# Fused cross-attention and FFN block: maxima and exponentials ahead of the gate chunk in the drain, six moves per group instead of eight

### Which function is being tuned?

```python
def _L0_xattn_ref(hidden_q, kv_c, Wq, w_kc_q, w_kc_kv, W_qr, W_kr, Wo):   # H = 16
    q_hk = (hidden_q @ Wq.T).reshape(Bv, Sv, H, K)
    q_big = _apply_rope(jnp.einsum('bshk,hkq->bshq', q_hk, w_kc_q), sin_q, cos_q)
    kv_r = _apply_rope(kv_c, sin_k[None], cos_k[None])
    q_r = jnp.einsum('bshq,hqr->bhsr', q_big, W_qr)
    k_r = jnp.einsum('bld,hdr->bhlr', kv_r, W_kr)
    attn = jax.nn.softmax(jnp.einsum('bhsr,bhlr->bhsl', q_r, k_r), axis=-1)
    ctx_c = jnp.einsum('bhsl,bld->bhsd', attn, kv_r)
    ctx_lat = jnp.einsum('bhsd,hkd->bhsk', ctx_c, w_kc_kv)
    return ctx_lat.transpose(0, 2, 1, 3).reshape(Bv, Sv, H * K) @ Wo.T

def _L0_ffn_ref(x, ...):      # HID = 704
    gate = jax.nn.silu(_qlinear(x, wq_gate, s_gate))
    return _qlinear(gate * _qlinear(x, wq_up, s_up), wq_down, s_down)

x = x + _L0_xattn_ref(_layernorm(x), ctx_512, ...)
x = x + _L0_ffn_ref(_layernorm(x), ...)
```

### What does the change do?

The moves of one group become six: per pair, one of 64 partitions and two of 32 in place of four of 32; the columns of one weight are reordered on the host to fit. In the drain, VectorE does the first maxima and the first shift ahead of the first gate chunk; ScalarE does both halves of the exponentials ahead of the first high part, the second tanh and the two copies of x to y; GpSimd scales two blocks of probabilities before its first low part. The scores of the second half wait for an old semaphore of the down product in place of the gate chunk. The first gate and up chunk waits for the high part of its input and takes the two products with the low part last.

```diff
--- before.py
+++ after.py
@@ -56,7 +56,7 @@
 UW = 2 * TILE
 KX = DIM // P
 GROUPS = PAIRS // 2
-MOVES = 8
+MOVES = 6
 BLK = PAIRS * S // P
 HC = -(-HID // P)
 HFULL = HID // P
@@ -378,11 +378,12 @@
 
                 sp.wait_ge(q_summed, UNITS * t + QC * g + 1)
                 for p in range(2):
+                    sp.dma_start(q_short[RB:RB + DC, g % 2, p, :],
+                                 q_mixed[DC * p:DC * p + DC, g % 2, 0, :]).then_inc(q_moved[g % 2], 16)
                     for e in range(2):
-                        for a in range(2):
-                            src, dst = DC * p + RB * e, DC * e + RB * a
-                            sp.dma_start(q_short[dst:dst + RB, g % 2, p, :],
-                                         q_mixed[src:src + RB, g % 2, a, :]).then_inc(q_moved[g % 2], 16)
+                        src, dst = DC * p + RB * e, (P - RB) * e
+                        sp.dma_start(q_short[dst:dst + RB, g % 2, p, :],
+                                     q_mixed[src:src + RB, g % 2, 1, :]).then_inc(q_moved[g % 2], 16)
 
             def body(t, attention, ending, more, queries=True):
                 if queries:
@@ -492,9 +493,9 @@
                     finish(v, 1)
 
             def last(u, v):
-                low_hidden(v, 0)
                 probs(u, 0)
                 probs(u, 1)
+                low_hidden(v, 0)
                 low_hidden(v, 1)
                 probs(u, 2)
                 probs(u, 3)
@@ -747,14 +748,14 @@
             def last(u, v):
                 copy_latent(u, GROUPS - 1)
                 tanh(v, 0)
+                exp_even(u, 0)
+                exp_shifted(0)
+                exp_even(u, 1)
+                exp_shifted(1)
                 high_hidden(v, 0)
+                tanh(v, 1)
                 for s in range(SUBS):
                     begin_y(v, s)
-                exp_even(u, 0)
-                exp_shifted(0)
-                tanh(v, 1)
-                exp_even(u, 1)
-                exp_shifted(1)
                 copy_prob_t(u, 0)
                 copy_prob_t(u, 1)
                 high_hidden(v, 1)
@@ -1034,10 +1035,10 @@
                             low_n(g)
 
             def last(u, v):
-                gate(v, 0)
                 maxima(u, 0)
                 maxima(u, 1)
                 shift(u, 0)
+                gate(v, 0)
                 maxima(u, 2)
                 maxima(u, 3)
                 shift(u, 1)
@@ -1186,12 +1187,14 @@
 
 
 
-            def scores(u, half, ending):
+            def scores(u, half, ending, last=False):
 
                 if half == 0:
                     pe.wait_ge(kvt_ready, u + 1)
                     pe.wait_ge(lat_ready, GROUPS * u + GROUPS)
-                if half == 1 and ending:
+                if half == 1 and last:
+                    pe.wait_ge(d_scaled, SUBS * (u - 1))
+                if half == 1 and ending and not last:
 
                     pe.wait_ge(gate_done, HC * (u - 1) + 1)
                 if half == 1 and peeled(u, 0):
@@ -1253,9 +1256,7 @@
 
             def gate_up(v, j, whole, last=False):
 
-                if j == 0 and last:
-                    pe.wait_ge(x2t_ready, v + 1)
-                if j == 0 and not last:
+                if j == 0:
                     pe.wait_ge(x2t_hi, v + 1)
                 if j == 2 and not last:
                     pe.wait_ge(gate_done, HC * v + 2)
@@ -1266,7 +1267,7 @@
                 parts = [(j * P, 0)] if j == HFULL else [(j * P, 0), (HID + HREST + j * P, TILE)]
                 for at, col in parts:
                     steps = [(k, ws, xs) for k in range(KX) for ws, xs in THREE if not (whole and ws == LO)]
-                    low_behind = j == 0 and col == 0 and not last
+                    low_behind = j == 0 and col == 0
                     if low_behind:
                         steps.sort(key=lambda step: step[2] == LO)
                     for i, (k, ws, xs) in enumerate(steps):
@@ -1359,8 +1360,8 @@
             def last(u, v, whole=False):
                 to_latent(u, GROUPS - 1)
                 gate_up(v, 0, whole, last=True)
-                scores(u, 0, True)
-                scores(u, 1, True)
+                scores(u, 0, True, last=True)
+                scores(u, 1, True, last=True)
                 gate_up(v, 1, whole, last=True)
                 pe.wait_ge(lat_ready, GROUPS * NT)
                 gate_up(v, 2, whole, last=True)
@@ -1448,6 +1449,8 @@
     rope_q = np.stack([mixed, long]).transpose(2, 3, 0, 1, 4)
 
     w_qr_t = np.asarray(L0_xattn_W_qr).transpose(0, 2, 1)[:, :, order].reshape(PAIRS, P, DCQ).transpose(1, 0, 2)
+    turned = np.concatenate([np.arange(2 * DC), 2 * DC + RB + np.arange(RB), 2 * DC + np.arange(RB)])
+    w_qr_t = np.concatenate([w_qr_t[:DC][:, :, turned], w_qr_t[DC:]])
     w_kr_t = np.asarray(L0_xattn_W_kr).transpose(0, 2, 1).reshape(PAIRS, P, DC).transpose(1, 0, 2)
 
     heads = np.arange(H).reshape(GROUPS, 2, 2).transpose(0, 2, 1).reshape(PAIRS, 2)
```

### What did one profiled run look like?

How to read it: one execution, slowest core, us unless ns; L and a number is a source line. 1 busy time by engine, 2 the same in 40 slices (tenths; PEclk the granted TensorE clock), 3 DMA queues, 4 the chain that set the end, 5 groups by cost and what they waited for, 6 DMA issues and landing times.

```text
span 411.6 us, 12270 instructions
## 1 busy us (share of the span) xinstructions
PE 388.8 (94%) x4549; PEld 345.9 (84%) x4549; DVE 295.9 (72%) x661; ACT 205.7 (50%) x781; POOL 223.1 (54%) x224
## 2 busy tenths in 40 slices
PE   7899979999999999999999999999999999987983
PEld 6788668797899999898989989998989998976882
DVE  2568947586868877787778687787778677756662
ACT  2339648513773259413961367324940396128542
POOL 1238657534784358535864568435854486344333
PEclk9999999999999999999999999999999999998998
DMA  8996121102110131002110131002200111020000
GB/s 276 320 281 206 38 77 50 41 18 61 50 30 21 27 90 51 26 26 73 58 32 17 37 89 29 22 26 86 54 26 26 50 57 27 24 68 2 1 28 29
DMA packets 34111, 26.21 MB, mean 64 GB/s; under 512 B 12064, under 2 KB 33440, under 8 KB 34080
## 3 DMA queue, kind: packets, MB, share of 16 engines
q1 hardware_dynamic: 27936, 20.47, 17.2%
q10 hardware_dynamic: 6144, 5.32, 4.6%
HBM read 15.28 MB, written 2.10 MB: 42 GB/s over the span
## 4 chain that ended last, share of the span: by engine, by line
PE 81%; DVE 6%; ACT 3%; issue 3%; DMA 2%; POOL 2%; SPq 1%; POOLq 0%; ACTq 0%; DVEq 0%
PE banks L1152 30%; PE banks L1242 11%; PE banks L1175 10%; PE banks L1275 10%; PE banks L1290 4%; PE banks L1233 4%; PE banks L1206 4%; PE banks L1220 4%; PE banks L1094 2%; DMA wkcq_in<-in_w_kc_q 1%; SPq L384 1%; DVE kvs L844 1%; ACT prob L551 1%; DVE tanh_g L924 1%; DVE qsin L834 1%
## 5 line engine op out<-in xcount | busy, mean ns | idle before, releaser
L1152 PE MATMUL banks<-xt,a_w 128*128 128x256 f32 x1152 | 158.2, 286 | 3.0 <-DVE a_w L943 2.1
L1152 PEld LDWEIGHTS banks<-xt,a_w 128*128 128x128 f32 x1152 | 142.7, 189 | 8.0 <-issue 3.0
L447 POOL TENSOR_TENSOR q_long<-q_long,qsin 128x512 f32<-128x512 f32 x64 | 83.2, 1300 | 96.6 <-DVE qsin L834 96.3
L551 ACT ACTIVATE prob<-banks,rowmax 128x64 f32<-128x64 f32 x224 | 67.6, 355 | 22.4 <-DVE rowmax L862 22.4
L834 DVE TENSOR_TENSOR qsin<-banks,ropeq 128x512 f32<-128x512 f32 x96 | 65.3, 681 | 0.0
L534 ACT ACTIVATE latent<-banks 128x512 f32<-128x512 f32 (+1 forms) x39 | 19.5, 520 | 87.2 <-PE banks L1175 86.8
L833 DVE TENSOR_TENSOR q_long<-banks,ropeq 128x512 f32<-128x512 f32 x64 | 43.9, 686 | 24.4 <-PE banks L1152 24.0
L447 POOL TENSOR_TENSOR q_mixed<-q_mixed,qsin 128x512 f32<-128x512 f32 x32 | 41.0, 1281 | 27.8 <-DVE qsin L834 27.6
L551 ACT ACTIVATION_READ_ACCUMULATOR prob<-banks,rowmax 128x1 f32 x224 | 55.5, 250 | 0.0
L1275 PE MATMUL banks<-x2t,gu_w 128*128 128x256 f32 x352 | 52.0, 291 | 1.8 <-DVE x2t L913 1.8
L1275 PEld LDWEIGHTS banks<-x2t,gu_w 128*128 128x128 f32 x352 | 45.4, 191 | 7.3 <-issue 5.0
(11 more groups left out here) (94 smaller groups left out, 526.4 us busy)
## 6 DMA issues: line engine op xcount, KB each, us to landing
q_short<-q_mixed SPq DMA_DIRECT2D x256, 32.0 KB, 1.9
xn<-in_x SPq DMA_DIRECT2D x8, 256.0 KB, 2.8
wq_in<-in_wq SPq DMA_DIRECT2D x8, 256.0 KB, 6.8
wq_in<-in_wo_t ACTq DMA_DIRECT2D x4, 512.0 KB, 5.5
xres<-in_x SPq DMA_DIRECT2D x8, 256.0 KB, 2.8
out_y<-y SPq DMA_DIRECT2D x16, 128.0 KB, 1.7
wkcq_in<-in_w_kc_q SPq DMA_DIRECT2D x8, 192.0 KB, 7.1
gu_in<-in_gate_up_t ACTq DMA_DIRECT2D x2, 704.0 KB, 8.3
```

Source lines behind the costliest of these rows:

```text
L447: pool.tensor_tensor(q, q, qsin[:, n % 2, :], ALU.add).then_inc(q_summed, 1)
L551: last = act.activation(prob[:, b, cols], s_bank[2 * (b // 2) + g % 2][:, at:at + S], ACT.Exp, bias=rowmax[:, b, g:g + 1], accum_out=rowsu ...
L1152: mm = pe.matmul(q_ps[n % 2][:, half * TILE:(half + 1) * TILE], a_w[:, ws, k, g, kind, half, :], xt[:, xs, k, :], start=(i == 0), stop=(i ...
```

### How long did it take before?

| | before |
|---|---|
| median of 3 runs (lowest, highest) | 411.84 us (410.32, 413.49) |
| the profiled execution: its time, its span | 413.42 us, 411.6 us |
| busy: TensorE, VectorE, GpSimd, ScalarE | 388.8, 295.9, 223.1, 205.7 us |
| TensorE busy in 90 to 360 us | 269.4 of 270 us |
| TensorE busy in 370 to 380 us, granted clock in 375 to 380 us | 6.6 of 10 us, 0.75 |
| share of the last chain on TensorE | 81% |
| a move of q_short, from issue to landing | 1.9 us (256 moves) |

### What happened to the run time?

The kernel needs nearly the same time, 0.42% less.

| | before | after |
|---|---|---|
| median (lowest, highest), 22 runs each, side by side | 413.28 us (410.32, 414.79) | 411.41 us (409.39, 413.75) |
| ratio after to before | | 0.9958, 95% interval 0.9941 to 0.9974 |
| the profiled execution: its time, its span | 413.42, 411.6 us | 409.68, 407.9 us |
| busy: TensorE, VectorE, GpSimd, ScalarE | 388.8, 295.9, 223.1, 205.7 us | 389.2, 295.7, 223.0, 205.7 us |
| TensorE busy, 90 to 360 us | 269.4 us | 269.4 us |

A forecast was written before the change was run, and what follows sets the result against it. TensorE was taken as always busy from about 90 to 360 us, leaving three places to act: -1.25 + 0.5 - 0.3 = about -1.05 us, or 410.8 us, between 408.8 and 412.9 us.

The forecast's parts named there:

- the moves: End of the first tile: six SyncE issues end two 0.63 us steps earlier, within TensorE's 2.4 us wait; 1.25 us off.
- the drain: Drain: maxima before VectorE's gate chunk bring the first sums about 0.55 us later; 0.5 us lost through to the end.
- the last tile: Last tile's first gate and up product: starts before its low part, only two of eight matmuls go ahead; 0.3 us off.
- the later second tanh: Drain, ScalarE: delays the second gate chunk and the bank the fourth gate and up product needs; within the 0.5 us loss.
- The other side of the forecast: Drain held up some 2 us by the second tanh, TensorE's clock falling further, 64-partition moves giving nothing: 413.5 us.

### Why was the prediction right on the outcome, and where its terms were off?

The main cause is the number of issues on the SyncE queue at one place. At the end of the first tile TensorE waited for eight small moves that this queue issues one after the other, 0.63 us from one start to the next. With the six moves alone, and the drain as before, the kernel took 0.9948 of the time of before (0.9918 to 0.9979). With the rest of the change alone, and eight moves, it took 1.0010 (0.9984 to 1.0037). With six moves only in that one group of 32, the whole change's time came back: 0.9953 against 0.9958. And with fourteen moves in that group the kernel before took 1.0111 of its time, with 3.79 us more at the moves, 0.63 us for each added issue.

The forecast was 410.8 us, about 1 us less than 411.84: 1.25 us off for the moves, 0.5 us lost in the drain, 0.3 us off at the last tile. Measured were 411.41 us against 413.28 side by side, 1.7 us less (1.1 to 2.4).

- **The moves: right place, wrong size.** The forecast took two issue steps off, 1.25 us, and counted on all of it. In the traces the products start 0.96 us earlier after the first issue, 5.32 us in place of 6.28. The issues were shortened as forecast: a move of 64 partitions is issued in 0.59 us, like one of 32. What cut the gain was the next wait, 1.4 us for GpSimd's third sum of the same group, which ended only 0.14 us before the products. The forecast bounded its term by the old wait alone and did not ask who ends second. That its 1.25 us lies nearer than 0.96 to what the runs give for the moves (below) is luck, as nothing in its working stands for the rest. It also read eight issues and a landing from the chain; the chain has seven issue steps, and the landing of 1.85 us counts from the start of the eighth, which leaves the term as it is.
- **The drain: right sign, and about the right size up to the transposes.** Putting VectorE's gate chunk behind the first maxima delays the first sums: they come 5.92 us after the scores, 5.52 before. With the gate chunk alone put back in front they come after 5.32 us. So VectorE's list costs 0.60 us there, and the earlier exponentials, for which the forecast counted nothing, give 0.20 back: in the kernel before, the sums had waited for the last of them. The first transposes come 0.40 us later. Up to the second attend (the second product of the probabilities with the context) the loss is 0.76 us in the trace of the change, 0.34 and 0.88 us in two other kernels with the same drain; 0.5 was forecast.
- **The drain: one step of it was wrong.** The forecast said that the later second tanh holds up the fourth gate and up product. In the trace of the change that product begins right behind the transposes and waits for no gate chunk: the one that it needs had ended some 0.3 us before. Only with the gate chunk put back first did it wait, 0.69 us.
- **The drain: TensorE's clock was left out of the sum.** All three kernels with the new drain lose the same 0.40 us up to the first transposes, and differ behind them, with the granted clock. In the kernel before, the clock is at half for some 3 us of the drain (0.50 from 378 to 380 us, 0.78 in the 2 us behind); as long in the kernel with the drain alone changed, which loses 0.34 us in all. In the two that lose 0.76 and 0.88 us it is at half for some 7 us. With the gate chunk first it is low for some 7 us too, but from about 375.5 us on in place of 372.5, so that more work falls into it, and the second attend comes 0.78 us later than in the change although its transposes come 0.61 us earlier.
- **The last tile: right.** The stage from the first projection to the last down products takes 18.57 to 18.61 us in the four kernels that let the first gate and up product start early, and 18.79 to 18.86 us in the four others: 0.2 us, where 0.3 was forecast.

Added up, the terms as the traces show them give some 0.3 to 0.9 us less, depending on the drain's loss, below the measured 1.7. The moves are where the sum falls short: measured by time the six moves alone are worth 2.1 us by the ratio (0.9 to 3.4) and 1.1 us by the medians, and two kernels that differ only in that one group are 2.4 us apart; the trace shows 0.96. The traces offer one reason. In a kernel with only the order of the dimensions changed, the granted clock fell to 0.50 in the wait of 2.3 us for eight moves, and the 24 products behind the wait took 2.84 us in place of 1.53. Of three traces with eight moves there, one shows the fall; of four traces with six moves, where the wait is 1.4 us, none does. The Trainium skill, "TensorE: Matmul & The Clock Gate", section "What's actually happening", tells of a gate that passes half or all of the clock's pulses, so 1.2 or 2.4 GHz. The rows agree: the stretches stand at 0.50 or 1.00, and stretches in which it changes lie between. The mean granted clock of every run is on record too, and it does not settle this. It averages 0.9944 over the runs with six moves alone and 0.9915 over those of the kernel before beside them, which points the same way; but with only the order of the dimensions changed it averages 0.9889 against 0.9914, with eight moves on both sides. How often the fall happens was not measured over many traces, so what part of the missing 1 us is the clock and what part the spread of the runs stays open.

The 3.7 us between the two profiled spans must not be read as the gain. Some 1.4 us of it lies in the weight loads before 34 us: a fold of weights started there at 34.18 us before and at 32.81 us after, and a kernel with eight moves and only the new order started it at 33.11 us. Another 1.7 us lies behind the last down products, where SyncE waited 3.3 us for the last store before and 1.5 us after; it waited 3.1 us in the kernel with the whole change but six moves in one group only.

The other side of the forecast, 413.5 us through a held-up drain and moves of 64 partitions that give nothing, did not come: the moves gave their gain, and the drain's loss stayed under 1 us.

### What carries over to other kernels?

A queue that issues small transfers one by one (0.63 us each here) works like a serial engine: look for the one place where a consumer waits for the last of them, count issues there, and ignore the places where the consumer is busy anyway. Before taking a whole wait as the prize, find who would end second; here GpSimd did, and kept 1.4 us of a 2.4 us wait. The Trainium skill, "Trainium Kernel Development and Optimization", section "Key Constraints", says that issuing from several engines saves only the issue time; that is just the cost found here, but no run here issued these moves from a second queue.

### What did the runs show of the hardware that was not expected?

- The issue time of a move on the SyncE queue does not follow its size: 0.59 us with 16, 32 or 64 partitions of 1 KB, and 0.63 us from one start to the next.
- A wait of 2.3 us in a stream of products can cost 3.6: in one trace of three TensorE's clock fell to half in such a wait, and the 24 products behind it took 1.31 us more. After a wait of 6.2 us the next 36 products took 2.36 us more (5.50 in place of 3.14), at a granted clock of 0.50 in the stretch read.
